# Graph layer on 8192 nodes: rectifier in ScalarE's affine pass, half statistics swapped block by block, x loaded early in the second reading

## What was changed

Three things. The rectifier moves from VectorE into ScalarE's pass, by the function `Prelu` with `alpha` 0.01 in the place of `Identity`. The statistics of each block, six numbers on each partition, are swapped between the two halves of the partitions by a product with a permutation matrix, block by block as blocks are closed, and copied into a second half of `stats`; one `bn_aggr` over both halves then gives the mean and variance of all nodes, and the two products with the averaging matrix at the end are gone. The two loads of x come behind the second tile of the second reading.

```diff
-XT_BEFORE_END = 5
+XT_AT = 2
...
-    again.insert(len(again) - XT_BEFORE_END, None)
-    again.insert(len(again) - XT_BEFORE_END, None)
+    again[XT_AT:XT_AT] = [None, None]
...
-        stats = sb("stats", [P, G, 6])
+        stats = sb("stats", [P, 2, G, 6])
...
+            def other_half(f):
+                pe.wait_ge(z_stat, f + 1)
+                if f >= 1:
+                    pe.wait_ge(other_stat, f)
+                nc.tensor.matmul(m0[:, 0:6], swap, stats[:, 0, f], start=True, stop=True).then_inc(swapped, 1)
...
                     product(u)
-
-            pe.wait_ge(mv_ready, 1)
-            nc.tensor.matmul(m0[:, 0:1], half, mv[:, 0:1], start=True, stop=True).then_inc(mean_mm, 1)
-            pe.wait_ge(q_ready, 1)
-            nc.tensor.matmul(m0[:, 0:1], half, fin[:, 1:2], start=True, stop=True).then_inc(var_mm, 1)
+                    if ch is not None and ch["final"] is not None and ch["final"] >= 1:
+                        other_half(ch["final"] - 1)
+
+            other_half(G - 1)
...
-                nc.scalar.activation(part, part, ACT.Identity, bias=fin[:, 6:7],
-                                     scale=fin[:, 5:6]).then_inc(affine, 1)
+                nc.scalar.activation(part, part, ACT.Prelu, bias=fin[:, 1:2], scale=fin[:, 0:1],
+                                     alpha=SLOPE).then_inc(affine, 1)
...
-                nc.vector.bn_stats(stats[:, f, :], row).then_inc(z_stat, 1)
+                nc.vector.bn_stats(stats[:, 0, f, :], row).then_inc(z_stat, 1)
+                for e in ([f - 1] if f >= 1 else []) + ([f] if f == G - 1 else []):
+                    dve.wait_ge(swapped, e + 1)
+                    nc.vector.tensor_copy(stats[:, 1, e, :], m0[:, 0:6]).then_inc(other_stat, 1)
...
+            dve.wait_ge(other_stat, G)
             dve.wait_ge(z_stat, G)
-            nc.vector.bn_aggr(mv[:], stats[:].rearrange("p g s -> p (g s)")).then_inc(mv_ready, 1)
-            dve.wait_ge(mean_mm, 1)
-            dve.wait_ge(mv_ready, 1)
-            link(nc.vector.tensor_copy(fin[:, 4:5], m0[:, 0:1]))
-            link(nc.vector.tensor_tensor(fin[:, 0:1], mv[:, 0:1], fin[:, 4:5], ALU.subtract))
-            link(nc.vector.tensor_tensor(fin[:, 1:2], fin[:, 0:1], fin[:, 0:1], ALU.mult))
-            nc.vector.tensor_tensor(fin[:, 1:2], fin[:, 1:2], mv[:, 1:2], ALU.add).then_inc(q_ready, 1)
-            dve.wait_ge(var_mm, 1)
-            nc.vector.tensor_scalar(fin[:, 2:3], m0[:, 0:1], BN_EPS, None, ALU.add).then_inc(bnv_ready, 1)
+            link(nc.vector.bn_aggr(mv[:], stats[:].rearrange("p h g s -> p (h g s)")))
+            nc.vector.tensor_scalar(fin[:, 2:3], mv[:, 1:2], BN_EPS, None, ALU.add).then_inc(bnv_ready, 1)
...
-            def leaky(t):
-                dve.wait_ge(affine, t + 1)
-                part = z[:, TS * t:TS * (t + 1)]
-                nc.vector.scalar_tensor_tensor(part, part, SLOPE, part, ALU.mult, ALU.max).then_inc(leaky_done, 1)
-
-            leaky(0)
             for ld in xt_loads:
                 wait_load(dve, ld)
             for t in range(CH):
-                if t + 1 < CH:
-                    leaky(t + 1)
-                dve.wait_ge(leaky_done, t + 1)
+                dve.wait_ge(affine, t + 1)
                 part = z[:, TS * t:TS * (t + 1)]
                 nc.vector.tensor_tensor(part, part, tile(xt_loads[t // RB])[:, t % RB],
                                         ALU.add).then_inc(out_ready, 1)
...
-    same = np.tile(np.eye(F, dtype=np.float32), (2, 2))
-    consts = np.concatenate([eye, 0.5 * same, np.ones((P, F), np.float32)], axis=1)
+    consts = np.concatenate([eye, np.roll(eye, F, axis=1), np.ones((P, F), np.float32)], axis=1)
```

More of the change, by code:

```diff
@@ L164, in layer_kernel @@
         cst = sb("cst", [P, 2 * P + F])
-        ident, half, ones = cst[:, 0:P], cst[:, P:2 * P], cst[:, 2 * P:2 * P + F]
+        ident, swap, ones = cst[:, 0:P], cst[:, P:2 * P], cst[:, 2 * P:2 * P + F]
         w2 = sb("w2", [P, 2 * F])
@@ L201, in layer_kernel @@
         h_ready, ht_tp, ht_ready, x_mm, x_ready = sem("h_ready"), sem("ht_tp"), sem("ht_ready"), sem("x_mm"), sem("x_ready")
-        mv_ready, mean_mm, q_ready, var_mm, bnv_ready, bnr_ready, ab_ready = (
-            sem(n) for n in ("mv_ready", "mean_mm", "q_ready", "var_mm", "bnv_ready", "bnr_ready", "ab_ready"))
-        affine, leaky_done, out_ready, out_st = sem("affine"), sem("leaky_done"), sem("out_ready"), sem("out_st")
+        swapped, other_stat = sem("swapped"), sem("other_stat")
+        bnv_ready, bnr_ready, ab_ready = sem("bnv_ready"), sem("bnr_ready"), sem("ab_ready")
+        affine, out_ready, out_st = sem("affine"), sem("out_ready"), sem("out_st")
         def tile(ld):
@@ L479, in _ @@
                         close_final(ch)
+            dve.wait_ge(other_stat, G)
             dve.wait_ge(z_stat, G)
-            nc.vector.bn_aggr(mv[:], stats[:].rearrange("p g s -> p (g s)")).then_inc(mv_ready, 1)
-            dve.wait_ge(mean_mm, 1)
-            dve.wait_ge(mv_ready, 1)
-            link(nc.vector.tensor_copy(fin[:, 4:5], m0[:, 0:1]))
-            link(nc.vector.tensor_tensor(fin[:, 0:1], mv[:, 0:1], fin[:, 4:5], ALU.subtract))
-            link(nc.vector.tensor_tensor(fin[:, 1:2], fin[:, 0:1], fin[:, 0:1], ALU.mult))
-            nc.vector.tensor_tensor(fin[:, 1:2], fin[:, 1:2], mv[:, 1:2], ALU.add).then_inc(q_ready, 1)
-            dve.wait_ge(var_mm, 1)
-            nc.vector.tensor_scalar(fin[:, 2:3], m0[:, 0:1], BN_EPS, None, ALU.add).then_inc(bnv_ready, 1)
+            link(nc.vector.bn_aggr(mv[:], stats[:].rearrange("p h g s -> p (h g s)")))
+            nc.vector.tensor_scalar(fin[:, 2:3], mv[:, 1:2], BN_EPS, None, ALU.add).then_inc(bnv_ready, 1)
             dve.wait_ge(bnr_ready, 1)
-            link(nc.vector.tensor_tensor(fin[:, 5:6], fin[:, 3:4], gam[:], ALU.mult))
-            link(nc.vector.tensor_tensor(fin[:, 7:8], fin[:, 4:5], fin[:, 5:6], ALU.mult))
-            nc.vector.tensor_tensor(fin[:, 6:7], bet[:], fin[:, 7:8], ALU.subtract).then_inc(ab_ready, 1)
+            link(nc.vector.tensor_tensor(fin[:, 0:1], fin[:, 3:4], gam[:], ALU.mult))
+            link(nc.vector.tensor_tensor(fin[:, 4:5], mv[:, 0:1], fin[:, 0:1], ALU.mult))
+            nc.vector.tensor_tensor(fin[:, 1:2], bet[:], fin[:, 4:5], ALU.subtract).then_inc(ab_ready, 1)
             xt_loads = [ld for ld in loads if ld["kind"] == "xt"]
-            def leaky(t):
-                dve.wait_ge(affine, t + 1)
-                part = z[:, TS * t:TS * (t + 1)]
-                nc.vector.scalar_tensor_tensor(part, part, SLOPE, part, ALU.mult, ALU.max).then_inc(leaky_done, 1)
-            leaky(0)
             for ld in xt_loads:
```

## The computation

```python
# x: 8192 x 64, adj: 8192 x 8192, both fp32; W: 64 x 64; b, gamma, beta: 64
h = jnp.maximum(_layernorm(x, axis=-1), 0.0)
A = adj + I
d = rsqrt(A.sum(axis=1))
out = (d[:, None] * A * d[None, :]) @ (h @ W + b)
mean, var = out.mean(axis=0), out.var(axis=0)
out = (out - mean) * rsqrt(var + 1e-5) * gamma + beta
return x + leaky_relu(out, negative_slope=0.01)
```

## Baseline

| | before |
|---|---|
| time, median of 3 runs | 879.37 us (876.15 to 880.23) |
| profiled execution | 879.76 us, span 878.0 us |
| VectorE busy | 667.4 us (76%) |
| TensorE matmul busy | 554.0 us (63%) |
| ScalarE busy | 49.5 us (6%) |
| GpSimd busy | 49.8 us (6%) |
| DMA | 344.87 MB, mean 393 GB/s |
| load queue | 95.4% of 16 engines' span |

### Profiler output for the unedited kernel

The page is one execution under the profiler, slowest core; times in us unless marked ns, Lnnn a source line. Parts: engine busy times, 40 slices in busy tenths (PEclk is TensorE's granted clock), DMA queues, the critical chain, the costliest instruction groups (busy, mean ns, idle before and its releaser), DMA issues.

```text
span 878.0 us, 10875 instructions
## 1 busy us (share of the span) xinstructions
PE 554.0 (63%) x4388; PEld 352.3 (40%) x4388; DVE 667.4 (76%) x709; ACT 49.5 (6%) x121; POOL 49.8 (6%) x46
## 2 busy tenths in 40 slices
PE   0214442517273737466766859697989889978861
PEld 0213331304142424244444535464656556644431
DVE  2999999999989898998889898999998522100005
ACT  0101100000000000000000000000000033100002
POOL 0112110000100010000000100000110000000000
PEclk9999556768695969696979888898999899999986
DMA  8999949899999999999999999999999999999992
GB/s 320 423 422 421 421 169 423 356 421 371 394 414 393 420 380 423 386 423 362 409 391 421 380 421 396 421 422 421 418 422 420 420 421 420 421 420 421 422 384 99
DMA packets 50689, 344.87 MB, mean 393 GB/s; under 512 B 5968, under 2 KB 8144, under 8 KB 9168
## 3 DMA queue, kind: packets, MB, share of 16 engines
q1 hardware_dynamic: 49872, 343.95, 95.4%
q10 hardware_dynamic: 768, 0.23, 0.1%
HBM read 342.07 MB, written 2.10 MB: 392 GB/s over the span
## 4 chain that ended last, share of the span: by engine, by line
issue 83%; DVE 10%; POOL 4%; DMA 2%; SPq 0%; POOLq 0%; ACT 0%; DVEq 0%
DVE racc L434 6%; POOL dinv L249 2%; DMA tiles<-adjt_dram 2%; POOL y L253 1%; DVE z L501 1%; DVE var L461 1%; DVE mean L452 0%; DVE z L511 0%; POOL rstd L245 0%; DVE y L472 0%; DVE tiles L466 0%; SPq L231 0%; DVE tiles L424 0%; DVE mean L453 0%; DVE racc L439 0%
## 5 line engine op out<-in xcount | busy, mean ns | idle before, releaser
L276 PE MATMUL acc<-tiles,y 128*64 128x256 f32 x4096 | 501.3, 405 | 157.5 <-DMA tiles<-adjt_dram 152.7
L434 DVE TENSOR_TENSOR racc<-tiles,racc 128x1024 f32<-128x1024 f32 x448 | 526.0, 1229 | 29.2 <-DMA tiles<-adjt_dram 19.5
L276 PEld LDWEIGHTS acc<-tiles,y 128*64 128x64 f32 x4096 | 306.3, 146 | 341.2 <-DMA tiles<-adjt_dram 180.2
L405 DVE TENSOR_TENSOR z<-acc,z 128x256 f32<-128x256 f32 x11 | 4.7, 424 | 124.5 <-PE acc L276 124.5
L316 PE MATMUL dps<-cst,rs 128*128 128x1 f32 x128 | 22.7, 298 | 56.6 <-DVE rs L442 56.6
L298 PE MATMUL m<-cst,tiles 128*128 128x128 f32 x32 | 8.9, 434 | 78.3 <-DVE tiles L467 78.3
L249 POOL TENSOR_TENSOR dinv<-deg,power 128x4 f32<-128x4 f32 x16 | 22.8, 1428 | 550.2 <-ACT deg L366 550.2
L316 PEld LDWEIGHTS dps<-cst,rs 128*128 128x128 f32 x128 | 21.3, 252 | 64.2 <-DVE rs L442 58.7
L434 DVE TENSOR_TENSOR racc<-tiles 128x1024 f32<-128x1024 f32 x32 | 37.8, 1221 | 7.0 <-DMA tiles<-adjt_dram 6.5
L298 PEld LDWEIGHTS m<-cst,tiles 128*128 128x128 f32 x32 | 5.7, 217 | 81.0 <-DVE tiles L467 56.6
L409 DVE TENSOR_TENSOR z<-dps,z 128x256 f32<-128x256 f32 x16 | 6.8, 424 | 25.1 <-ACT z L377 24.7
(11 more groups left out here) (36 smaller groups left out, 86.3 us busy)
## 6 DMA issues: line engine op xcount, KB each, us to landing
tiles<-adjt_dram SPq DMA_DIRECT2D x322, 1024.0 KB, 16.2
z<-x_dram SPq DMA_DIRECT2D x1, 2048.0 KB, 11.4
tiles<-xt_dram SPq DMA_DIRECT2D x2, 1024.0 KB, 27.4
out_dram<-z SPq DMA_DIRECT2D x8, 256.0 KB, 2.0
cst<-consts_dram ACTq DMA_DIRECT2D x1, 160.0 KB, 4.5
w<-w_dram ACTq DMA_DIRECT2D x2, 16.0 KB, 6.1
bias<-b_dram ACTq DMA_DIRECT2D x1, 32.0 KB, 6.6
gam<-gamma_dram ACTq DMA_DIRECT2D x2, 0.2 KB, 7.5
```

Source lines behind the costliest of these rows:

```text
L276: mm = nc.tensor.matmul(bank[F * h:F * (h + 1), 0:HALF], y[:, RB * u["c"] + k, :], tile(ld)[:, k, HALF * h:HALF * (h + 1)], start=first an ...
L434: nc.vector.tensor_tensor(part, tile(ld)[:, 2 * a:2 * a + 2], other[:, 2 * a:2 * a + 2], ALU.add).then_inc(summed, 1)
```

## Measured

Faster: a run takes 0.68% less time than it did.

| | before | after |
|---|---|---|
| time, median of 10 runs | 881.02 us (875.9 to 884.57) | 874.87 us (870.81 to 878.9) |
| ratio, 95% interval | | 0.9932 [0.9913, 0.995] |
| profiled execution | 879.76 us, span 878.0 us | 875.32 us, span 873.5 us |
| start of the last tile's products | 857.53 us | 857.98 us |
| VectorE's last sum of a bank to ScalarE's first pass | 5.16 us | 4.61 us |

The kernel became 0.68% faster: 6.0 us by the ratio, with a 95% interval from 4.4 to 7.7 us. In the two traces the part behind the last product is 4.95 us shorter (18.48 - 13.53). Their spans differ by 4.5 us only, because the trace after began its last tile 0.45 us later.

A forecast was written before the change was run, and what follows sets the result against it. The load queue was taken to bound the kernel until the last tile; 0 from the loads of x, 0.5 us from the statistics and 4.3 from the output part made 4.8 us less: 874.6 us, between 871.0 and 878.0.

The forecast's parts named there:

- the loads of x: Load queue in the second reading: moving two 1 MB loads leaves its bytes and the last tile's start unchanged, 0 us.
- the statistics: Behind the last product: two sums and two matrix products go, a copy, one product and a larger aggregate come; about 0.5 us gained.
- the output part: From ScalarE's start to the span's end: rectifier inside ScalarE's passes, 13.3 us before, 9.0 forecast, 4.3 us less.
- ScalarE was to set the pace: Output part: ScalarE's passes, 0.72 us each, set the pace instead of VectorE's sixteen operations at 0.60 us.
- a second activation table: Rival at ScalarE's new function: own table load of 1.28 us; with the load gaps about 882 us, alone 875.9.
- gaps in the loads: Part of the rival: two slots fewer open gaps of 6 us or more at the start of the second reading.

## Review

### Why the prediction was right

The prediction was 4.8 us less, in three steps: nothing from the loads of x, since the load queue sets when the last tile begins; 0.5 us from the statistics; 4.3 us from the output part (from ScalarE's start to the end of the span, 13.3 us before, 9.0 forecast), where ScalarE was to set the pace. The runs showed 6.0 us less (0.9932, interval 4.4 to 7.7 us). The traces showed 4.95 us less behind the last product: 0.55 from the statistics and 4.40 from the output part (8.92 us).

The three steps held, with sizes within 0.1 us in the traces. That the forecast time of 874.6 us lies so near the measured 874.87 is in part luck: it started from 879.37 us, the median of three runs, where ten runs gave 881.02, and the 1.65 us by which this was low were nearly met by the 1.35 us by which the two medians lie further apart (6.15 us) than forecast. Within the output part two small misses offset each other: the last addition ended 6.48 us after ScalarE's start, not 6.4, and the span ended 2.44 us behind it, not 2.6.

**The main cause is the rectifier's move into ScalarE's pass.** Before, VectorE did sixteen operations on the eight parts of the output, one every 0.60 us once the first parts were there, and was done 10.76 us after ScalarE's start. Its last four operations, from the timeline before:

```profile
872.96 0.68 DVE L511 TENSOR_TENSOR z<-z,tiles 128x512 f32<-128x512 f32 x1
873.56 0.68 DVE L501 SCALAR_TENSOR_TENSOR z<-z 128x512 f32<-128x512 f32 x1
874.16 1.28 DVE L511 TENSOR_TENSOR z<-z,tiles 128x512 f32<-128x512 f32 x2
```

ScalarE's own eight passes took 5.75 us. With the rectifier in those passes they take 5.76 us, VectorE has eight additions left, and the last one ends 6.48 us after ScalarE's start. With this part alone the kernel took 876.6 us against 880.61, ratio 0.996 [0.9947, 0.9972], and its trace is 4.32 us shorter from VectorE's last sum of a bank to the end. The step that ScalarE would now set the pace held: the passes begin every 0.71 us ((5.76 - 0.80) / 7), where two additions back to back took 1.28 us before, which is 0.60 us from one to the next. The predicted pace of 0.72 us divided the whole 5.75 us by eight; the forecast end did not suffer, because it was added up from the 5.75 us itself. The groups by line, of before and of after, show that the new function costs no more for each element. These of before:

```profile
L384 ACT ACTIVATE z<-z,fin 128x512 f32<-128x512 f32 x8 | 5.7, 800 | 38.1 <-DVE fin L494 38.1
```

And these of after:

```profile
L388 ACT ACTIVATE z<-z,fin 128x512 f32<-128x512 f32 x8 | 5.8, 801 | 32.6 <-DVE fin L495 32.6
L359 ACT ACT_TABLE_LOAD x1 | 1.3, 1283 | 17.0 <-DVE tiles L461 17.0
```

One pass is 801 ns against 800. The Trainium skill, page "ScalarE: Activation LUTs", section "Step-by-step: what each stage is for", says that throughput is one element per cycle and lane whatever the function; by that page the passes should not have grown, and the trace agrees.

**The rival, a second activation table, did not come.** The prediction named as its strongest danger a table load of 1.28 us for the new function, together with gaps in the loads of 6 us or more, about 882 us in all. After the change there is still one table load in the whole trace, at the squares of the layer norm, and no gap: the DMA moved 420 and 421 GB/s in every stretch from 660 to 840 us. That Prelu needs no load of its own behind the copies and squares was not to be seen in the trace before; only the run showed it. On this point the forecast took a chance and had no row to read it from. The Trainium skill, page "ScalarE: Activation LUTs", section "Table sets: the hidden batching unit", says that the cheap functions stand in every set (relu, copy, identity and abs are its examples); it does not list this one.

**The statistics gave 0.55 us, as forecast (0.5).** Before, 2.41 us passed from the end of the last `bn_stats` (860.87) to the start of the operation that adds the epsilon (863.28); after the change it is 1.86 us (861.32 to 863.18). One trip from VectorE to TensorE and back is gone, with the three small operations ahead of it. The one that stays kept VectorE waiting 0.54 us, and the aggregate over 192 elements took 1.02 us, a little more than the 0.9 estimated; over 96 it took 0.59. With this part alone the time from VectorE's last sum of a bank to ScalarE's start was 4.60 us, against 5.16 before (5.26 in the traces of the rectifier alone and of the loads alone, which left the statistics as they were, so the gain is 0.55 to 0.65 us); the ratio of the times, 0.9992 [0.9978, 1.0006], is too coarse to show it.

**The loads of x gave nothing, as forecast.** The tempting reading is the hole: TensorE stood idle for 5.49 us, just before the end, while the loads of x passed through the queue. But the queue was the bound there, with and without the hole, and its bytes are the same. From the start of the tile before the hole to the start of the last tile, seven loads later, 17.32 us passed before the change (840.21 to 857.53) and 17.31 after it (840.67 to 857.98). What the hole cost TensorE was paid back within the next four tiles. The busy time by stretch of the kernel before shows this (the last three columns are the granted clock, the DMA share and GB/s):

```profile
842.00:844.00 2.00, 0.16 (x2) 0.00 (x0) 0.00 (x0) 0.00 (x0) 0.00 (x0) 1.00 1.04 426
844.00:846.00 2.00, 0.00 (x0) 0.00 (x0) 0.00 (x0) 0.00 (x0) 0.00 (x0) 0.96 1.00 410
846.00:848.00 2.00, 0.36 (x2) 0.29 (x4) 0.00 (x0) 0.00 (x0) 0.00 (x0) 0.50 0.98 410
848.00:850.00 2.00, 2.00 (x12) 1.10 (x10) 0.00 (x0) 0.00 (x0) 0.00 (x0) 0.50 1.02 426
850.00:852.00 2.00, 2.00 (x14) 1.03 (x12) 0.00 (x0) 0.00 (x0) 0.00 (x0) 0.50 1.01 422
852.00:854.00 2.00, 2.00 (x18) 1.27 (x16) 0.00 (x0) 0.00 (x0) 0.00 (x0) 0.83 0.69 291
854.00:856.00 2.00, 2.00 (x22) 1.27 (x20) 0.00 (x0) 0.00 (x0) 0.00 (x0) 1.00 0.39 164
```

In the hole, in which TensorE does nothing, the granted clock falls to 0.50, the lower level of 1.2 GHz, and TensorE is then busy without a break through the last tile. From 854 us the clock is full again, a tile costs 1.95 us at that clock against the 2.49 us of its load, and the last tile begins at 857.53, within 0.1 us of the loads' pace. With the loads of x moved alone, the clock stays at 1.00 here and the time does not fall: ratio 1.0008 [0.9989, 1.0026]. The whole change with those loads put back took 876.02 us against 880.61, ratio 0.9952 [0.9934, 0.9969]; from the start of the last sum to the end its trace has 13.52 us, that of the whole change 13.53.

**What stays open.** The runs of the whole change show about 1 us more (6.0) than its trace has behind the last product (4.95). That lies within the interval, and a gain of more than 1.0 us from the loads alone is excluded at 95%. No run tells a real microsecond, of the loads and the other two parts together, from chance; the start of the last tile alone differs by 2.65 us between the six traces.

### What to carry to other kernels

At the end of a kernel, count the passes of the engine with the most work for each element, not the busy shares of the whole span: ScalarE was 6% busy and its pass had room for the rectifier, while VectorE's sixteen operations set the output's pace. Moving work into a pass that must be made anyway took it off that chain for nothing here (801 ns a pass against 800); look for a table load of the new function, which the trace before can't rule out. Closing a hole in the work of an engine that waits for loads gains nothing while the queue that feeds it is full, the bytes stay the same and the engine catches up before the last load lands; ask first whether the last landing would come sooner.

### What the runs showed of the hardware beyond what was expected

- A product of 128 x 6 between two short copies of VectorE cost 0.69 us in the whole change, from the start of one copy to the start of the other (861.23 to 861.92), of which the product was 0.36 us. Taking one such trip out gains little when the aggregate behind it doubles from 96 to 192 elements and grows by 0.43 us (0.59 to 1.02).
- VectorE's additions take 0.68 to 0.69 us each in all six traces. With nothing to wait for the next operation starts after 0.60 us; behind ScalarE's passes one starts every 0.70 to 0.71 us. The stores land 2.1 us after their issue (median), now that they come every 0.7 us, and landed after 2.0 us when they came every 1.2 us.
- The clock fell to its lower level in the hole before the end and cost TensorE time that the end hardly paid for: in the kernel before, four tiles took 9.59 us, while four tiles at the full clock and the loads' pace take 4 x 2.48 = 9.92 us. Even at the lower clock for part of them they fit. The time of the seven loads up to the last tile is 17.32 to 17.43 us in the four traces with the hole, and 17.31 and 17.33 in the two without it, so the hole and the lower clock cost 0.1 us at most.
